# One block for the second norm and the router, with inverse roots kept in rows

## The diff under test

`norm_stage` is no longer called. Its work moves into the router's block, in six steps of four spans of 384 tokens. Centring is one fp32 product on `resid`. ScalarE squares and copies the centred span to `xn`; VectorE does so for spans 1, 3, 5 and 7. The variances of four spans go to four groups of 32 partitions of one bank, so root and reciprocal are of 128 x 384, and one fp32 product a span with `select` spreads the inverse roots. VectorE then scales `xn` in place. Single PSUM banks replace pairs for logits, affinities and gates, and the order of each engine's work is written out.

```diff
-        select = sb("select", [D, 12, D])
-        mean_col = sb("mean_col", [D, 1])
+        select = sb("select", [D, 4, D])
+        mean_cols = sb("mean_cols", [D, 32])
...
-        norm_stage(nc, "norm2", resid, xn, centre, mean_col, select, eye, eps,
-                   [(gu_raw[:, :, :], egu_t), (down_raw[:, :, :], ed_t)])
...
+            BY_VECTOR = (1, 3, 5, 7)
...
             def _(pe):
+                def centring(n):
+                    if n >= 2:
+                        squared_after(pe, n - 2)
+                    pe.matmul(cen_ps[:, n % 2, 0:XC], centre[:, :].bitcast(F32), resid[:, span(n)],
+                              start=True, stop=True).then_inc(centred, 1)
+
+                def variance(i):
+                    after(pe, std_ready, i)
+                    for c in range(SPANS):
+                        squared_after(pe, i * SPANS + c)
+                        mm = pe.matmul(var_ps[32 * c:32 * c + 32, 0:XC], mean_cols[:, :], sq[:, c, :],
+                                       start=True, stop=True)
+                    mm.then_inc(var_ready, 1)
+
+                def spreading(i):
+                    pe.wait_ge(inv_std_ready, i + 1)
+                    if i % 2 == 0:
+                        after(pe, counted, i)
+                    for c in range(SPANS):
+                        n = i * SPANS + c
+                        after(pe, normed, n - 1)
+                        pe.matmul(inv_ps[:, n % 2, 0:XC], select[:, c, :], inv_std[:, i % 2, :],
+                                  start=True, stop=True).then_inc(spread, 1)
...
+                for g in (2, 4):
+                    spreading(g)
+                    spreading(g + 1)
+                    logits(g)
+                    if g == 2:
+                        for n in range(18, 20):
+                            centring(n)
+                        variance(4)
+                    turn_affinities(g)
+                    logits(g + 1)
+                    if g == 2:
+                        for n in range(20, 24):
+                            centring(n)
+                    count(g)
+                    turn_affinities(g + 1)
+                    if g == 2:
+                        variance(5)
+                    turn_gates(g)
+                    count(g + 1)
+                    turn_gates(g + 1)
...
             def _(act):
+                def tiles(lo, hi):
+                    for n in range(lo, hi):
+                        if n in BY_VECTOR:
+                            continue
+                        act.wait_ge(centred, n + 1)
+                        after(act, var_ready, n // SPANS)
+                        act.activation(sq[:, n % SPANS, :], cen_ps[:, n % 2, 0:XC], ACT.Square)
+                        act.activation(xn[:, span(n)], cen_ps[:, n % 2, 0:XC], ACT.Copy).then_inc(squared_s, 1)
+
+                def root(i):
+                    act.wait_ge(var_ready, i + 1)
+                    after(act, inv_std_ready, i - 1)
+                    act.activation(std[:, i % 2, :], var_ps[:, 0:XC], ACT.Sqrt, bias=eps[:, 0:1]).then_inc(std_ready, 1)
...
+                tiles(0, 6)
+                root(0)
+                tiles(6, 8)
+                root(1)
                 affinities(0)
+                tiles(8, 12)
                 affinities(1)
+                tiles(12, 14)
+                store_gates(0)
+                tiles(14, 16)
+                root(2)
+                root(3)
+                high_weights(0)
+                store_gates(1)
+                tiles(16, 18)
+                affinities(2)
+                tiles(18, 20)
+                affinities(3)
+                tiles(20, 24)
+                root(4)
+                root(5)
+                high_weights(1)
+                store_gates(2)
+                store_gates(3)
+                affinities(4)
+                high_weights(2)
+                affinities(5)
+                high_weights(3)
+                store_gates(4)
+                store_gates(5)
...
             def _(dve):
+                def tile(n):
+                    dve.wait_ge(centred, n + 1)
+                    dve.tensor_copy(xn[:, span(n)], cen_ps[:, n % 2, 0:XC]).then_inc(copied_v, 1)
+                    after(dve, var_ready, n // SPANS)
+                    dve.wait_ge(copied_v, BY_VECTOR.index(n) + 1)
+                    dve.tensor_tensor(sq[:, n % SPANS, :], xn[:, span(n)], xn[:, span(n)], ALU.mult).then_inc(squared_v, 1)
+
+                def inverse(i):
+                    dve.wait_ge(std_ready, i + 1)
+                    after(dve, spread, (i - 1) * SPANS)
+                    dve.reciprocal(inv_std[:, i % 2, :], std[:, i % 2, :]).then_inc(inv_std_ready, 1)
+
+                def scale(i):
+                    for n in range(i * SPANS, (i + 1) * SPANS):
+                        squared_after(dve, n)
+                        dve.wait_ge(spread, n + 1)
+                        dve.tensor_tensor(xn[:, span(n)], xn[:, span(n)], inv_ps[:, n % 2, 0:XC],
+                                          ALU.mult).then_inc(normed, 1)
...
+                for n in BY_VECTOR:
+                    tile(n)
                 dve.wait_ge(score_clear, 1)
-                for i in range(STEPS):
-                    step(i)
+                inverse(0)
+                scale(0)
+                inverse(1)
+                best(0)
+                scale(1)
+                pick(0)
+                best(1)
+                pick(1)
+                for g in (2, 4):
+                    inverse(g)
+                    inverse(g + 1)
+                    keep_counts(g - 1)
+                    scale(g)
+                    scale(g + 1)
+                    best(g)
+                    pick(g)
+                    best(g + 1)
+                    pick(g + 1)
```

More of the change, by code:

```diff
@@ L44, in after @@
         eng.wait_ge(sem, n)
[L47 to L188, removed]
@@ L327, in _ @@
                 act.wait_ge(rest_in, 16 * 6)
-                for q in range(12):
-                    act.activation(select[:, q, :], eye[:, q:q + 1].broadcast_to([D, D]), ACT.Copy)
+                for c in range(4):
+                    act.activation(select[:, c, :], eye[:, 32 * c:32 * c + 1].broadcast_to([D, D]), ACT.Copy)
                 act.wait_ge(qk_turned, 1)
@@ L348, in _ @@
                 pool.memset(mean_all[:, :], 4.0 / D)
-                pool.memset(mean_col[:, :], 1.0 / D)
+                pool.memset(mean_cols[:, :], 1.0 / D)
                 pool.memset(ones[:, :], 1.0)
@@ L921, in sem @@
                 return ctx.enter_context(nc.semaphore(name))
-            N = 3
-            Q = N * TC // 128
+            SPANS, BLOCKS = 4, 3
+            STEPS = XSTEPS
+            N = STEPS * SPANS
+            Q = XT // 128
             W = E + 8
-            STEPS = TILES // N
             CHUNKS = [0, 4, 8, 12, NE]
+            BY_VECTOR = (1, 3, 5, 7)
+            sq = sb4("sq2", [D, SPANS, XC])
+            std = sb4("std", [128, 2, XC])
+            inv_std = sb4("inv_std2", [128, 2, XC])
             note = sb4("note", [128, 2])
-            SPANS, BLOCKS = 4, 3
             gw_wide = sb4("gw_wide", [D, 32])
@@ L946, in tower @@
             gate_t_sb = sb4("gate_t_sb", [128, 2, 2, 128])
-            logit_ps = ctx.enter_context(nc.psum_tensor("logit_ps", [128, 2, 512], F32))
-            aff_ps = ctx.enter_context(nc.psum_tensor("aff_ps", [128, 2, 512], F32))
-            gate_ps = ctx.enter_context(nc.psum_tensor("gate_ps", [128, 2, 512], F32))
-            count_ps = ctx.enter_context(nc.psum_tensor("count_ps", [128, 512], F32))
+            cen_ps = ctx.enter_context(nc.psum_tensor("cen2_ps", [D, 2, 512], F32))
+            inv_ps = ctx.enter_context(nc.psum_tensor("inv2_ps", [D, 2, 512], F32))
+            var_ps = ctx.enter_context(nc.psum_tensor("var2_ps", [128, 512], F32))
+            logit_ps = ctx.enter_context(nc.psum_tensor("logit_ps", [128, 512], F32))
+            aff_ps = ctx.enter_context(nc.psum_tensor("aff_ps", [128, 512], F32))
+            gate_ps = ctx.enter_context(nc.psum_tensor("gate_ps", [128, 512], F32))
+            COUNT_AT = XC
+            loaded = sem("loaded")
+            centred = sem("centred")
+            squared_s = sem("squared_s")
+            squared_v = sem("squared_v")
+            copied_v = sem("copied_v")
+            var_ready = sem("var_ready")
+            std_ready = sem("std_ready")
+            inv_std_ready = sem("inv_std_ready")
+            spread = sem("spread")
+            normed = sem("normed")
             logits_ready = sem("logits_ready")
@@ L954, in tower @@
             wide_ready = sem("wide_ready")
-            gates_kept = sem("gates_kept")
             score_clear = sem("score_clear")
@@ L973, in tower, with span, squared_after, aff_of @@
             block = ctx.enter_context(nc.Block())
-            def aff_of(i):
-                return aff_ps[:, i % 2, 0:XC].rearrange("p (b c e) -> p b c e", b=BLOCKS, c=SPANS)[:, :, :, 0:E]
+            def span(n):
```

(143 more changed lines are left out.)

## What the kernel has to compute

```python
def _layernorm(x, axis=-1, eps=1e-05):
    m = jnp.mean(x, axis=axis, keepdims=True)
    v = jnp.var(x, axis=axis, keepdims=True)
    return (x - m) / jnp.sqrt(v + eps)
...
        logits = xf @ gate_w.T
        affinity = jax.nn.sigmoid(logits)
        routing_scores = affinity + expert_bias
        _, sel = jax.lax.top_k(routing_scores, TOP_K)
        sel_aff = jnp.take_along_axis(affinity, sel, axis=1)
        gating = sel_aff / (sel_aff.sum(axis=-1, keepdims=True) + 1e-09)
...
    h = h + _L0_ffn_ref(_layernorm(h, axis=-1), ...)
```

## The kernel as it stood

| what | before |
|---|---|
| median of 3 runs | 1003.92 us (1002.6 to 1006.94) |
| the profiled execution's own time | 1003.2 us |
| its span in the trace | 1001.4 us |
| TensorE busy | 923.8 us, 92% |
| VectorE busy | 679.2 us, 68% |
| ScalarE busy | 648.4 us, 65% |
| GpSimd busy | 651.0 us, 65% |
| mean granted clock of TensorE | 0.96 |

### One profiled run, no edit

The page is one execution under the profiler, slowest core; times in us unless marked ns, Lnnn a source line. Parts: engine busy times, 40 slices in busy tenths (PEclk is TensorE's granted clock), DMA queues, the critical chain, the costliest instruction groups (busy, mean ns, idle before and its releaser), DMA issues. The chain is left out here.

```text
span 1001.4 us, 24488 instructions
## 1 busy us (share of the span) xinstructions
PE 923.8 (92%) x6928; PEld 837.8 (84%) x6928; DVE 679.2 (68%) x2493; ACT 648.4 (65%) x2228; POOL 651.0 (65%) x660
## 2 busy tenths in 40 slices
PE   5999969999999999999969965999998998999997
PEld 4888848999999999999959824898998988989987
DVE  1555557777777777777744486778676775777766
ACT  1333349999988999989944342575665765756655
POOL 1444448778888778887755265677685775766665
PEclk9999979999999999999987965999999999999999
DMA  9777224343333344333311002232332322323322
GB/s 338 251 237 242 95 75 142 109 128 133 118 109 109 112 130 135 112 109 109 109 57 79 1 13 76 98 126 99 129 128 93 122 108 97 127 101 125 128 101 93
DMA packets 30634, 120.21 MB, mean 120 GB/s; under 512 B 3578, under 2 KB 15098, under 8 KB 26106
## 3 DMA queue, kind: packets, MB, share of 16 engines
q1 hardware_dynamic: 28440, 113.05, 32.8%
q10 hardware_dynamic: 2018, 5.13, 1.3%
HBM read 112.56 MB, written 5.60 MB: 118 GB/s over the span
## 5 line engine op out<-in xcount | busy, mean ns | idle before, releaser
L1245 POOL TENSOR_TENSOR hidden_lo<-hidden,hidden_hi 128x384 fp32r<-128x384 f32 x216 | 239.1, 1107 | 115.7 <-ACT hidden_hi L1356 114.1
L753 ACT ACTIVATE probs<-probs,neg_max 128x144 f32<-128x144 f32 x576 | 230.9, 405 | 3.0 <-DVE neg_max L849 2.8
L1414 DVE TENSOR_TENSOR silu<-silu,gates 128x384 f32<-128x384 f32 x192 | 127.5, 664 | 90.9 <-ACT silu L1342 59.1
L1342 ACT ACTIVATE silu<-g_ps 128x384 f32<-128x384 f32 x216 | 105.3, 487 | 83.7 <-PE g_ps L1284 82.0
L1356 ACT ACTIVATE hidden_hi<-hidden 128x384 fp32r<-128x384 f32 x216 | 113.3, 524 | 62.3 <-DVE hidden L1385 55.3
L655 PEld LDWEIGHTS attn_ps<-k_sb,y 128*128 128x128 f32 x1024 | 136.5, 191 | 6.6
L655 PE MATMUL attn_ps<-k_sb,y 128*128 128x144 f32 x1024 | 141.8, 287 | 0.0
L589 POOL TENSOR_TENSOR probs<-probs,inv_sum 128x1152 f32<-128x1152 f32 x64 | 135.3, 2114 | 0.0
L849 DVE CUSTOM_DVE_ANT_0 probs<-attn_ps,bias 128x144 f32<-128x144 f32 x512 | 126.6, 299 | 9.0 <-PE attn_ps L655 6.9
L1385 DVE TENSOR_TENSOR hidden<-silu,u_ps 128x384 f32<-128x384 f32 x216 | 119.5, 553 | 14.4 <-PE u_ps L1284 2.6
L753 ACT ACTIVATION_READ_ACCUMULATOR probs<-probs,neg_max 128x1 f32 x576 | 110.3, 192 | 0.0
(11 more groups left out here) (177 smaller groups left out, 2142.2 us busy)
## 6 DMA issues: line engine op xcount, KB each, us to landing
bias<-cb_dram SPq DMA_DIRECT2D x32, 1152.0 KB
gates<-gates_dram SPq DMA_DIRECT2D x48, 768.0 KB, 4.0
patches<-xp SPq DMA_DIRECT2D x32, 858.0 KB, 4.5
bias_rest<-cb_dram SPq DMA_DIRECT2D x64, 72.0 KB
out<-resid ACTq DMA_DIRECT2D x6, 768.0 KB, 3.7
gu_raw<-egu_t SPq DMA_DIRECT2D x1, 2176.0 KB, 8.2
down_raw<-ed_t SPq DMA_DIRECT2D x1, 1088.0 KB, 10.4
cb_dram<-cb_sb SPq DMA_DIRECT2D x64, 4.5 KB
```

Source lines behind the costliest of these rows:

```text
L753: a = act.activation(probs[:, par, m, t, :], probs[:, par, m, t, :], ACT.Exp, bias=neg_max[:, par, m, t:t + 1], scale=-1.0, accum_out=row_ ...
L1245: pool.tensor_tensor(hidden_lo[:, s, :], hidden[:, s % 2, :], hidden_hi[:, s, :].bitcast(F32), ALU.subtract).then_inc(hidden_split, 1)
L1414: dve.tensor_tensor(silu[:, s % 2, :], silu[:, s % 2, :], gates[:, bass.ds(b + s * XC, XC)], ALU.mult).then_inc(gates_free if last else ga ...
```

## Forecast, written ahead of the run

VectorE was taken to carry one chain: 64 us busy plus waits made 96 us, with the 4.4 us tail 100.4 against 94, so 1004 + 6.4, about 1010 us, less 2 for overlap: 1008 us, range 996 to 1017 us.

## Timing with the edit

Run time stayed within half a per cent, up by 0.48%.

| what | before | after |
|---|---|---|
| median | 1004.57 us (20 runs) | 1010.68 us (20 runs) |
| ratio to before | | 1.0048, 95% interval 1.0032 to 1.0063 |
| the profiled execution's own time | 1003.2 us | 1013.79 us |
| its span | 1001.4 us | 1012.0 us |
| norm and router, first work of the stage to first work of the expert stage | 93.8 us (520.75 to 614.52) | 97.0 us (522.61 to 619.65) |

The kernel is slower by half a per cent. The stage that was rewritten is 3.3 us longer in this trace, and the expert stage, whose code is the same, 5.5 us. TensorE's busy time over the whole run stayed (923.8 to 925.1 us), though the new block issues fewer products.

The account below looks back on a forecast made before the run.

Parts of the forecast that it names:

- slower being the likeliest: Whole kernel: slower by over 0.5% had chance 0.47, within 0.5% 0.28, faster by over 0.5% 0.25.
- a reciprocal costs per column: VectorE in the merged block: 7 ns a column, so 2.8 us for each reciprocal of 384 columns, 17 us for six.
- The other side of the prediction: If the reciprocal is pipelined, 384 columns cost near 0.6 us, six give back 13 us, kernel near 995 us.
- all of the 15 us lie on the chain: VectorE in the merged block: all its busy time, with 17 us estimated for six reciprocals, lies in one chain.
- VectorE's work of 64 us: Merged block: the router's 30 us plus scalings 13 us, tiles 4 us and reciprocals 17 us, 64 us busy.
- VectorE's waits, 32 us less 2 for overlap: Merged block: estimated waits of 10, 6, 9, 4 and 3 us; 2 us taken off because some overlap.
- The start: Opening of the merged block: VectorE waits 10 us until the first root.
- the four tiles that I had counted apart: VectorE's new work in the merged block: four tiles of about 1.0 us, 4 us, counted as busy time.
- The waits for spreads: Merged block: VectorE waits 6 us for spreads that come slower than they are used.
- The openings of steps 2 and 4: Merged block: about 9 us of VectorE's waits, as logits wait for scaling and affinities' turn for centring, squares and variance.
- The stage: 100.4 less 2 us: Norm and router: 96 us of VectorE's work and waits plus its 4.4 us idle tail, less 2 us, against 94 before.

## Looking back

### Why the prediction was right in sum, and where its parts missed

The prediction was 1008 us, 996 to 1017, slower being the likeliest; measured were 1010.68 us, 1.0048 of before (1.0032 to 1.0063).

The slowdown has two parts. In four traces of the merged block the rewritten stage is 2.6 us longer on average than in three traces of before, and the unchanged expert stage behind it 4.8 us. Together that is more than the medians of these kernels rose (1.9 to 6.2 us), as single traced executions are not the median ones, so the second part's share of the median is not known exactly. The prediction put all of the change into the stage (4.4 us more) and nothing behind it, so that its 1008 us came near to 1010.68 us is in part luck.

The main cause inside the rewritten stage: merging norm and router took almost no idle time from VectorE and gave it more work. It was busy 57.6 us and idle 31.7 us before, and is busy 62.9 us and idle 29.8 us after (63.0 and 28.5 us in a second trace). The new work is chiefly six reciprocals of 384 columns at 2.52 us, 15.0 us, where six of 12 columns had cost 1.4 us; dropping the rounding to high parts (12.0 us) pays for most but not all of it. With the inverse roots made by ScalarE instead, from one table, the same merged block took 87.25 us instead of 94.9 to 97.0 us, and the kernel 1000.13 us, 0.9948 (0.9929 to 0.9967) of before. So merged without the wide reciprocals on VectorE the kernel gains; with them it loses. With the one edit on GpSimd that this run needed besides (the gates of step 3 made ahead of the weights of experts 4 and 5), and the reciprocals left in place, the stage took 97.0 us and the kernel 1011.07 us, so that edit is not the reason.

Point by point:

- That a reciprocal costs per column, 2.8 us for 384 columns, worked out from 207 ns for 9 columns and 228 ns for 12: right in kind, 2.52 us measured, (2523 - 228) / 372 = 6.2 ns a column instead of the 7 estimated. The other side of the prediction, a pipelined reciprocal of 0.6 us and a kernel of 995 us, fell by this row. The Trainium skill, page "VectorE: DVE Perf Modes", section "Walkthrough: the 8-slice pipeline in each mode", says that the reciprocal runs by iterative divide steps with a repeat count of 8; the trace agrees in that it costs far more per column than a multiplication of the same 384 columns, which took 554 ns in all.
- That all of the 15 us lie on the chain: too strong. Without them VectorE idled 4.2 us more, so about 10 of 15 us counted. The prediction had put the whole 17 us of its estimate into VectorE's chain.
- VectorE's work of 64 us: 62.9 us measured, with the 24 scalings at 554 ns, 13.2 us as estimated.
- VectorE's waits, 32 us less 2 for overlap: 29.8 us idle measured, but by misses that cancel. The start was put at 10 us of waiting and was 4.9 us before the first reciprocal, as the four tiles that I had counted apart lie in it. The waits for spreads were put at 6 us and were 12.6 us. The openings of steps 2 and 4 waited 4.0 and 1.3 us for the affinities, not 9.
- The stage: 100.4 less 2 us predicted, and 97.0, 96.0, 97.0 and 94.9 us in four traces (two of the changed kernel, one with only the order of GpSimd's gates changed, one with only the addresses changed), against 93.8, 93.4 and 93.7 us in three traces of before: on average 2.6 us longer.
- The step that failed is one that the prediction left unsaid, that nothing changes behind the stage. The expert stage, whose code is the same, took 386.9, 386.8 and 386.7 us before and 392.4, 389.5, 392.1 and 392.5 us in these four traces.

What the expert stage loses is seen at single places. TensorE pauses at six places of it, 327 products apart, in both kernels, and the profile puts these pauses to "issue", time in which the engine waits for nothing that the profile shows. Most are either near 1 us or near 3 us long. The first of the six in the kernel before, and after that in the kernel after:

```profile
639.13 0.43 PE L1282 MATMUL g_ps<-f_hi,gu_hi 128*128 128x384 f32 x1 [0.93 <-issue]
```

```profile
646.73 0.43 PE L1320 MATMUL g_ps<-f_hi,gu_hi 128*128 128x384 f32 x1 [3.42 <-issue]
```

It was 0.93 to 1.00 us in the three traces of before and 2.8 to 3.4 us in all eight traces of the merged block. In the kernel before the third and the fourth pause are the long ones (2.99 and 3.65 us), in the kernel after the first, second, fourth and fifth (3.42, 3.65, 2.95 and 2.90 us). Behind nearly every long pause TensorE's granted clock stood at 0.50 (1.2 GHz) for 3.4 us. In the kernel before this is so twice:

```profile
765.00:768.30 3.30, 3.30 (x12) 3.30 (x12) 1.82 (x2) 1.06 (x3) 1.01 (x1) 0.50 0.27 101
830.00:833.20 3.20, 3.20 (x12) 3.20 (x11) 1.38 (x1) 0.90 (x2) 1.00 (x1) 0.50 0.09 33
```

and in the kernel after four times:

```profile
647.40:650.80 3.40, 3.40 (x12) 3.40 (x11) 1.94 (x2) 1.28 (x3) 1.01 (x1) 0.50 0.10 37
712.30:715.60 3.30, 3.09 (x10) 3.10 (x11) 0.64 (x1) 0.90 (x2) 0.68 (x1) 0.50 0.29 108
838.60:841.90 3.30, 3.30 (x12) 3.30 (x11) 1.39 (x2) 0.90 (x2) 1.01 (x1) 0.50 0.26 99
903.40:906.80 3.40, 3.40 (x12) 3.40 (x12) 1.29 (x1) 0.90 (x2) 1.00 (x1) 0.50 0.43 168
```

The length of the expert stage goes with the number of these stretches in all eleven traces (those at the stage's two ends, which every trace has, are left out):

| kernel | pauses over 2.5 us | stretches at 0.50 | expert stage, us |
|---|---|---|---|
| before, three traces | 2, 2, 2 | 2, 2, 2 | 386.9, 386.8, 386.7 |
| after, first trace | 4 | 4 | 392.4 |
| after, second trace | 3 | 3 | 389.5 |
| after, only GpSimd's gates earlier | 4 | 4 | 392.1 |
| after, only the addresses as before | 4 | 4 | 392.5 |
| after, counts between the reciprocals | 4 | 4, the first twice as long | 393.3 |
| after, affinities turned first | 3 | 2 | 387.6 |
| after, roots on ScalarE, four table loads a pair | 3 | 3 | 390.3 |
| after, roots on ScalarE, one table load a pair | 3 | 4 | 392.0 |

So the 5.5 us of the first trace go with two more long pauses, each with its stretch at the lower clock; 5.5 / 2 gives an estimate of about 2.7 us a time. The pauses by themselves don't explain the length: all issue waits of TensorE in this stage come to 13.3 to 13.7 us in the three traces of before and to 14.7 to 16.5 us in the first four merged ones of the table, but also to 13.8 us in the last row, at 392.0 us. Why the long pauses move to other places, and why their number differs between executions of one kernel, stays open. Putting the tensors back at their old addresses left the stage at 392.5 us, so addresses are excluded. That the shorter program shifts where the instruction stream of the following stage has to be fetched would fit waits at issue, but no run tested it.

Two edits of order inside the merged block brought no gain that is clear of the variation of its stage (94.9 to 97.0 us). Keeping the counts between two reciprocals gave a stage of 95.1 us, and turning the affinities ahead of the next step's centring 94.9 us; in the second, a wait of 4.04 us fell to 1.31 us and the next one rose from 0.33 to 3.40 us.

### What to carry to other kernels

Before two stages are merged to overlap, write down busy and idle time of the engine that will carry both: the merge can win only idle time, and here it won 2 to 3 us of 31.7 and cost over 5 us of new work. Keep reciprocals narrow (turn the statistics so that they are a few columns wide) or give the inverse root to the engine with slack, and look at which tables its functions fetch. A wait that is removed by reordering one engine is not gone until the stage is shorter: follow it to the next wait of the same kind.

### What the runs showed of the hardware

- A table load of ScalarE took 1.28 us. With logarithm and exponential in turn there were four in a pair of steps; with one table named ahead there was one, and the two roots then ended in 4.0 us (550.40 to 554.38) instead of 7.4 us. The Trainium skill, page "ScalarE: Activation LUTs", section "Table sets: the hidden batching unit", says that one set holds both functions; the run agrees once that set was asked for by name.
- The spreads of each later pair of steps began at the lower of TensorE's two clock levels. In the kernel after the granted clock was 0.50 (1.2 GHz) from 586.0 us on, while TensorE did short work with gaps (2.16 us busy of the first 7.0, with one gap of 2.86 us and one of 1.47 us just before the spreads), and still for the first 3 us of the last pair's spreads, to 596.2 us; then it was 1.00 (2.4 GHz) to 602.0 us. Scalings followed at 1.28 us in the first stretch and about 0.8 us in the second:

```profile
593.00:596.20 3.20, 3.04 (x5) 1.79 (x6) 0.65 (x3) 0.46 (x1) 0.14 (x1) 0.50 0.14 36
596.20:602.00 5.80, 5.53 (x20) 1.64 (x18) 3.85 (x7) 0.21 (x1) 0.00 (x0) 1.00 0.00 0
```

- An unchanged stage behind a changed one took 2.7 to 5.7 us longer in four traces of the merged block with its own reciprocals and order, and 0.8 us longer in one with another order of TensorE's work. It lay in a few pauses of TensorE of near 3 us instead of 1 us, 32 of 34 of them followed by 3.4 us or more at a granted clock of 0.50. A difference of half a per cent of a kernel of a millisecond can lie in places that the edit doesn't touch, and only traces by stage show it.
